# Choosing the rows of a token-dropping feed-forward by ranks counted tile by tile, with statistics of both outcomes kept and the normalising done in two batches

**Trace summary.** The page is one execution under the profiler, slowest core; times in us unless marked ns, Lnnn a source line. Parts: engine busy times, 40 slices in busy tenths (PEclk is TensorE's granted clock), DMA queues, the critical chain, the costliest instruction groups (busy, mean ns, idle before and its releaser), DMA issues. The chain is left out here.

```text
span 2387.1 us, 36951 instructions
## 1 busy us (share of the span) xinstructions
PE 1918.5 (80%) x8782; PEld 1420.5 (60%) x8783; DVE 1022.6 (43%) x2957; ACT 403.9 (17%) x885; POOL 1377.4 (58%) x1444
## 2 busy tenths in 40 slices
PE   2899779999898957878788884389897987869991
PEld 0444347667676645667676662256565776658991
DVE  5422245554455433444344334746563654442224
ACT  0211111111111101222122210111111000013330
POOL 0000077777777737777777760477777777515551
PEclk7899989999999988999999996699999988869996
DMA  9748435445544433333333323333333343412226
GB/s 214 200 136 241 147 112 155 150 136 153 154 151 131 153 125 103 100 99 101 101 101 99 99 84 114 107 104 104 103 102 104 105 120 109 124 57 69 68 69 186
DMA packets 124560, 291.87 MB, mean 122 GB/s; under 512 B 27937, under 2 KB 66139, under 8 KB 117584
## 3 DMA queue, kind: packets, MB, share of 16 engines
q0 software_dynamic: 65376, 178.61, 25.7%
q1 hardware_dynamic: 43770, 70.03, 10.3%
q10 hardware_dynamic: 15328, 42.27, 5.7%
HBM read 218.25 MB, written 72.55 MB: 122 GB/s over the span
## 5 line engine op out<-in xcount | busy, mean ns | idle before, releaser
L334 POOL DMA_INDIRECT whole<-rel_table,row_idx x832 | 828.3, 996 | 300.9 <-issue 288.1
L408 PE MATMUL bank<-whole 128*125 x2700 | 659.6, 403 | 160.2 <-SPq L342 133.2
L408 PEld LDWEIGHTS bank<-whole 128*125 128x125 f32 x2700 | 523.4, 198 | 277.7 <-issue 188.3
L334 POOL DMA_INDIRECT whole<-row_table,row_idx x416 | 412.7, 992 | 136.9 <-issue 121.2
L360 DVE TENSOR_TENSOR whole<-iota_t,dst_of 128x750 f32<-128x750 f32 x225 | 200.0, 938 | 88.0 <-PE bank L408 59.2
L702 PE MATMUL bank<-whole,xts 128*125 128x512 f32 x400 | 177.6, 597 | 6.9 <-POOL xts L579 5.8
L970 PE MATMUL bank<-split 128*125 128x512 f32 (+1 forms) x750 | 170.0, 383 | 1.0 <-DVE split L1016 1.0
L970 PEld LDWEIGHTS bank<-split 128*125 128x125 f32 x750 | 132.7, 186 | 39.7 <-issue 11.6
L579 POOL COPY xts<-xnt 128x250 f32 x25 | 9.7, 395 | 233.4 <-PE bank L702 157.7
L1526 POOL DMA_INDIRECT side<-row,aux x58 | 56.1, 967 | 150.2 <-PE bank L1728 95.5
L702 PEld LDWEIGHTS bank<-whole,xts 128*125 128x125 f32 x400 | 75.2, 189 | 95.6 <-issue 87.0
(11 more groups left out here) (328 smaller groups left out, 2223.1 us busy)
## 6 DMA issues: line engine op xcount, KB each, us to landing
rel_table<-hst SPq DMA_DIRECT2D x25, 896.0 KB
rel_table<-hst ACTq DMA_DIRECT2D x25, 896.0 KB
whole<-in_L_gnn_bases SPq DMA_DIRECT2D x64, 240.0 KB, 8.9
whole<-rel_table,row_idx POOLq DMA_INDIRECT x832, 2.8
whole<-in_L_ffn_W SPq DMA_DIRECT2D x16, 512.0 KB, 7.9
whole<-row_table,row_idx POOLq DMA_INDIRECT x416, 2.8
whole<-done ACTq DMA_DIRECT2D x5, 1120.0 KB
rel_w<-whole SPq DMA_DIRECT2D x64, 64.0 KB, 3.2
```

Source lines behind the costliest of these rows:

```text
L334: e.indirect_dma_start(ring[:, c % SLOTS, 0:DIM], None, g.table, bass.IndirectOffsetOnAxis(ap=row_idx[:, c:c + 1].bitcast(U32), axis=0))\
L408: mm = e.matmul(ps[0:ROWS, 0:g.width], hots[h][:, j, :], ring[:, ds(slot, 1), 0:g.width].rearrange("p a d -> p (a d)"), start=False, stop= ...
```

**Starting point.**

- time, median of 3 runs: 2394.68 us (2391.16 to 2399.12)
- the profiled execution: 2389.08 us, span 2387.1 us
- PE busy: 1918.5 us, 80% of the span
- DVE busy: 1022.6 us, 43%
- POOL busy: 1377.4 us, 58%
- ACT busy: 403.9 us, 17%
- last row transfer of the second gather issued: before 1430 us
- search, update, normalising: about 1448 to 1524 us

**Computes.**

```python
def _L0_ffn_ref(x, attention_mask, wr, br, w1, b1, w2, b2):
    ...
    weights = (jnp.einsum('bsd,do->bso', x, wr) + br)[..., 0]
    k = max(1, int(CAPACITY * s))
    kk = k - 1 if k > 1 else 1
    _, idx = jax.lax.top_k(weights, k)
    sel_idx = idx[:, :kk]
    sel = jnp.take_along_axis(x, sel_idx[:, :, None], axis=1)
    h = jax.nn.gelu(jnp.einsum('bkd,dh->bkh', sel, w1) + b1)
    y = jnp.einsum('bkh,hd->bkd', h, w2) + b2
    w_sel = jnp.take_along_axis(weights, sel_idx, axis=1)
    y = y * w_sel[..., None]
    batch_idx = jnp.arange(b)[:, None]
    processed = jnp.zeros_like(x).at[batch_idx, sel_idx].set(y)
    return processed + x
```

**Patch.** The search is taken out. During the second gather each tile's weights are turned into a row on all partitions (TensorE, copied by ScalarE), and each tile's weights are compared with those of all tiles before it: VectorE writes the comparisons as 0/1 numbers in pieces of up to six tiles and counts them along the row; TensorE sums the same numbers down the partitions with a column of ones, which gives the counts for the earlier rows. A row's rank is the sum of its counts, and the rows of rank below 1561 are selected. For each tile the statistics of the row without (`stat`) and with (`stat1`) the feed-forward result are taken in the gather, and the selection picks between them. Update (VectorE), normalising (ScalarE) and store run in two batches of 20 and 5 tiles; TensorE transposes from `side` itself, and VectorE and ScalarE copy the transposes out. The loops over the tiles are written out. Loads of four experts' weights are issued after the stores of the rows, and the other weights of the second layer when the rows are chosen or after the last feed-forward part; the block of the search is merged into that of the second gather.

```diff
+        WIDE = 6
+        RINGS = 4
+        w_rows = aux[0:ROWS, 0:(TILES - 1) * ROWS]
+        compared = [hst[0:ROWS, a, at:at + WIDE * ROWS // 2].bitcast(BF16) for a, at in ((0, 1024), (0, 1408), (1, 128), (1, 512))]
+        from_own = hst[0:ROWS, 1, 0:ROWS]
+        stat1 = hst[0:ROWS, 1, 1536:1536 + 6 * TILES].rearrange("p (t s) -> p t s", s=6)
+        own_row = bank[6][0:ROWS, 0:ROWS]
+        later_ps = bank[7][0:ROWS, 0:TILES]
+        at_least, own_ge, own_tie, total = rk[:, 0:RINGS, :], rk[:, 4, :], rk[:, 5, :], rk[:, 6, :]
+        BATCHES = ((0, TILES - UNROLL), (TILES - UNROLL, TILES))
+
+        def pieces(t):
+            return [range(a, min(a + WIDE, t)) for a in range(0, t, WIDE)]
+
+        def pieces_before(t):
+            return sum(len(pieces(k)) for k in range(t))
...
+                e.dma_start(row_idx[:, :], src_rec).then_inc(s_idx_in, 16)
+                e.wait_ge(s_chosen, 1)
+                e.dma_start(wq, A["wq1"]).then_inc(s_dw_in, 16)
+                e.dma_start(wo, A["wo1"]).then_inc(s_dw_in, 16)
+                e.dma_start(gnn_w, A["gnn_w"]).then_inc(s_dw_in, 16)
+                e.wait_ge(s_y, TILES + 1)
+                e.dma_start(wkv1, A["wkv1"]).then_inc(s_dw_in, 16)
+                e.dma_start(rowb[0:65:32, 0, :], A["L1_mix_bout"].broadcast_to([3, DIM])).then_inc(s_dw_in, 16)
+                e.dma_start(rowb[0:65:32, 1, :], A["L1_gnn_b"].broadcast_to([3, DIM])).then_inc(s_dw_in, 16)
+                row_groups = row_table.rearrange("(t p) d -> p t d", p=ROWS)
+                for i in range(TILES // UNROLL):
+                    e.wait_ge(s_xn3, (i + 1) * UNROLL)
+                    for a, b in zip(SPLIT, SPLIT[1:]):
+                        e.dma_start(row_groups[a:b, i * UNROLL:(i + 1) * UNROLL, :], side[a:b, i * UNROLL:(i + 1) * UNROLL, :])\
+                            .then_inc(s_row_st, 16)
+                for x in range(LATE, EXPERTS):
+                    load_expert(e, x)
+                e.wait_ge(s_row_st, 32 * (TILES // UNROLL))
+                e.wait_ge(s_dw_in, 160)
...
+                def copy_weights_row(t):
+                    e.wait_ge(s_wrow, t + 1)
+                    e.activation(w_rows[:, t * ROWS:(t + 1) * ROWS], own_row, ACT.Identity).then_inc(s_wbc, 1)
...
                 copy_rows(0)
-                with e.Fori(1, TILES) as t:
+                for t in range(1, TILES):
                     copy_rows(t)
-                    gelus(e.snap(t - 1))
+                    copy_weights_row(t - 1)
+                    gelus(t - 1)
                 gelus(TILES - 1)
+                for t in range(TILES):
+                    e.wait_ge(s_upd, t + 1)
+                    e.activation(side[:, t, :], xres[:, t, :], ACT.Identity, bias=mean[:, t:t + 1], scale=rstd[:, t:t + 1])\
+                        .then_inc(s_xn3, 1)
+                for t in range(0, TILES, 2):
+                    e.wait_ge(s_x3tp, t + 1)
+                    e.activation(xnt[:, :, t * ROWS:(t + 1) * ROWS],
+                                 bank[t % UNROLL][:, 0:KB * ROWS].rearrange("p (k n) -> p k n", k=KB), ACT.Copy)\
+                        .then_inc(s_x3T[0], 1)
...
+                def turn_weights(t):
+                    e.wait_ge(s_wcol, t + 1)
+                    if t:
+                        e.wait_ge(s_own, t)
+                    e.transpose(own_row, wcol[:, t:t + 1].broadcast_to([ROWS, ROWS]), ident[0:ROWS, 0:ROWS]).then_inc(s_wrow, 1)
+
+                def count_later(t):
+                    for p, piece in enumerate(pieces(t)):
+                        n = pieces_before(t) + p
+                        e.wait_ge(s_marked, n + 1)
+                        for k in piece:
+                            mm = e.matmul(later_ps[:, k:k + 1],
+                                          compared[n % RINGS][:, (k - piece[0]) * ROWS:(k - piece[0] + 1) * ROWS],
+                                          one_col[0:ROWS, 0:1], start=False, stop=False, skip_group_check=True)
+                        mm.then_inc(s_summed, 1)
...
                 edges_and_mix(0)
                 e.wait_ge(s_cw_in, 96)
-                with e.Fori(1, TILES) as t:
+                for t in range(1, TILES):
                     edges_and_mix(t)
-                    ffn(e.snap(t - 1))
+                    turn_weights(t - 1)
+                    count_later(t - 1)
+                    ffn(t - 1)
+                turn_weights(TILES - 1)
+                count_later(TILES - 1)
+                e.matmul(later_ps, zeros[0:1, 0:ROWS], zeros[0:1, 0:1].broadcast_to([1, TILES]), start=False, stop=True,
+                         skip_group_check=True).then_inc(s_summed, 1)
                 ffn(TILES - 1)
+                for t in range(TILES):
+                    e.wait_ge(s_xn3, t + 1)
+                    if t >= UNROLL:
+                        e.wait_ge(s_x3T[(t - UNROLL) % 2], (t - UNROLL) // 2 + 1)
+                    for k in range(KB):
+                        mm = e.transpose(bank[t % UNROLL][:, k * ROWS:(k + 1) * ROWS], side[:, t, k * 128:(k + 1) * 128],
+                                         ident[0:ROWS, 0:ROWS])
+                    mm.then_inc(s_x3tp, 1)
...
                     ch(e.tensor_tensor(x, x, xns[0][:, :], ALU.add))
+                    ch.add(e.bn_stats(stat[:, t, :], x))
+
+                def compare_before(t):
+
+                    if t:
+                        e.wait_ge(s_wbc, t)
+                    for p, piece in enumerate(pieces(t)):
+                        n = pieces_before(t) + p
+                        if n >= RINGS:
+                            e.wait_ge(s_summed, n - RINGS + 1)
+                        cols = slice(piece[0] * ROWS, (piece[-1] + 1) * ROWS)
+                        wide = len(piece) * ROWS
+                        e.tensor_scalar(compared[n % RINGS][:, 0:wide], w_rows[:, cols], wcol[:, t:t + 1], None, ALU.is_ge, ALU.add,
+                                        accum_out=at_least[:, p, t:t + 1]).then_inc(s_marked, 1)
+
+                def compare_own(t):
+
+                    e.wait_ge(s_wrow, t + 1)
+                    if t < TILES - 1:
+                        e.wait_ge(s_wbc, t + 1)
+                    w = wcol[:, t:t + 1]
+                    ch.add(e.tensor_scalar(xns[2][:, 0:ROWS], own_row, w, None, ALU.is_ge, ALU.add, accum_out=own_ge[:, t:t + 1]))
+                    ch(e.scalar_tensor_tensor(xns[3][:, 0:ROWS], own_row, w, from_own, ALU.is_equal, ALU.mult))
+                    e.sem_inc(s_own, 1)
+                    ch(e.tensor_reduce(own_tie[:, t:t + 1], xns[3][:, 0:ROWS], AX.X, ALU.add))
 
                 def take_ffn(t):
                     e.wait_ge(s_y, t + 2)
-                    e.tensor_scalar(row(side, t), bank[5][0:ROWS, 0:DIM], wcol[:, ds(t, 1)], None, ALU.mult)\
-                        .then_inc(s_yread, 1)
-
-                build_onehots(e, g2, 0, Chain(e, s_vec, vec[0]))
-                split_biases(e, Chain(e, s_vec, vec[0] + 1))
+                    ch(e.tensor_scalar(side[:, t, :], bank[5][0:ROWS, 0:DIM], wcol[:, t:t + 1], None, ALU.mult))
+                    e.sem_inc(s_yread, 1)
+                    ch(e.tensor_tensor(xns[4][:, :], xres[:, t, :], side[:, t, :], ALU.add))
+                    ch(e.bn_stats(stat1[:, t, :], xns[4][:, :]))
...
+                ch(e.tensor_tensor(from_own, upper[0:ROWS, 0:ROWS], ident[0:ROWS, 0:ROWS], ALU.add))
+                ch(e.memset(rk[:, 0:RINGS, :], 0.0))
+                for t in range(TILES):
+                    if t >= 2:
+                        take_ffn(t - 2)
+                    if t:
+                        copy_x2T(t - 1)
+                    finish_row(t)
+                    if t:
+                        compare_own(t - 1)
+                    compare_before(t)
...
-                for x in range(LATE, EXPERTS):
-                    load_expert(e, x)
...
-                def search(keys, first):
-
-                    ch(e.memset(T, 0.0))
-                    c0 = ch.base + ch.n
-                    with e.Fori(0, 4) as i:
-                        c = Chain(e, s_vec, e.snap(i * 4) + c0)
-                        c(e.tensor_scalar(cand, digits[:, ds(i, 1), :].rearrange("p a j -> p (a j)"), T, None, ALU.add))
-                        e.tensor_tensor(marks, keys.unsqueeze(1).broadcast_to(wide), cand.unsqueeze(2).broadcast_to(wide),
-                                        ALU.is_ge).then_inc(s_mask, 1)
-                        e.wait_ge(s_count, i + (first + 1))
-                        c(e.tensor_reduce(tot16, bank[5][0:ROWS, 0:16 * TILES].rearrange("p (j t) -> p j t", j=16),
-                                          AX.X, ALU.add))
-                        c(e.scalar_tensor_tensor(tot16, tot16, float(TOPK), cand, ALU.is_ge, ALU.mult))
-                        c(e.tensor_reduce(T, tot16, AX.X, ALU.max))
-                    ch.n += 16
-
-                search(hi, 0)
-
-                ch(e.tensor_scalar(z, hi, T, 70000.0, ALU.is_gt, ALU.mult))
```

(163 more changed lines are left out.)

115 lines of the change are left out of this document (1 added, 114 removed).

**Effect.** Faster: a run takes 2.1% less time than it did.

The changed kernel takes 2342.38 us, median of 4 runs (2340.59 to 2344.02), beside 2392.99 us for the kernel before in the same comparison (4 runs): ratio 0.9785, 95% interval 0.9771 to 0.9799, about 51 us faster. The profiled execution after took 2340.59 us with a span of 2338.5 us.

A forecast was written before the change was run, and what follows sets the result against it. GpSimd's row-gather issue paces the second gather, TensorE close behind; behind its last tile nothing overlaps. Terms: -48 (search and statistics path) + 14 (TensorE) + 5 (weights) = -29 us, 2394.7 to 2366 us, range 2346 to 2388.

The forecast's parts named there:

- The forecast of 48 us for this stretch: Behind the second gather's last tile: 81 us become 27, plus about 6 for the last tile's comparisons, 48 us less.
- 27 were forecast: Behind the last sums: update 10 us, two scale computations about 4 each, selection some 2, transposes and copies about 7.
- 6 were: Last tile's comparisons, now ahead of its feed-forward part: about 6 us added.
- the 14 us that the second gather was to give back: Second gather: a transpose and up to 24 one-column products per tile on TensorE cost about 14 us over later tiles.
- 1.6 us of slack a tile: Second gather: TensorE waits 39.0 us for landings, about 1.6 us for each of 25 tiles; late tiles gain some 3.
- The price of a one-column product with its weight load: Second gather, TensorE: bf16 weight load recorded at 0.14 us, f32 loads with products 0.12 us apart; late tile gains some 3 us.
- the forecast's own 0.4 us for the transpose: Second gather: TensorE gets an added transpose of 0.4 us.
- The contention with the experts' weights: Third gather's start: 4 MB of expert weights, formerly loaded under the search, meet the first row gathers, about 5 us.

**Why the prediction was wrong in size and right in direction.**

**The main cause of the gain, as forecast: the search left the path.** In the kernel before, the search ran for 41 us behind the last feed-forward result of the second gather, beside little but loads of weights, and the third gather waited for what follows it, so every microsecond of the search counted. With the search alone left out of the kernel before, the time fell from 2394.4 to 2356.4 us (ratio 0.9848, 0.9826 to 0.9870), and the stretch from the last edge sums of the second gather to the start of the third from 100.2 to 59.6 us. The whole change shortened it to 49.7 us. By the trace the further 10 us come from the pass of statistics that is gone (8.8 us before) and from ScalarE normalising while VectorE updates (the normalising took 10 us behind the update before), less the new work in the stretch; no run separates these. The forecast of 48 us for this stretch was off by 2.5 us, in part by luck: what follows TensorE's last feed-forward product takes 22.7 us where 27 were forecast, and the part ahead of it grew by 7.9 us where 6 were.

**The step that failed: the 14 us that the second gather was to give back.** They were to come from late tiles in which TensorE's work grows by some 3 us, above 1.6 us of slack a tile. The stage became 5.6 us shorter instead, 20 us away from the forecast. One price was wrong and one term was missing:

- *The price of a one-column product with its weight load.* It was taken from the recorded length of one bf16 weight load, 0.14 us, and the spacing of f32 products, 0.12 us. In the trace 23 products take 1.44 us, 0.063 us each, because the loads overlap (23 of them cover 1.46 us). The work of the last tiles grows by 1.5 us, not 3. At 0.063 us the same sum over the late tiles leaves about 1 us in place of 14 (an estimate from that figure and from the forecast's own 0.4 us for the transpose and 1.6 us of slack). That TensorE's slack is small was right: with every product made three times TensorE's waits for landings fell from 37.6 to 15.7 us, GpSimd began to wait for it, and the time rose by 28 us to 2370.6 us.
- *The written-out loops.* The sum had no term for them. In the kernel before with nothing but these loops written out, ScalarE's loads of the tables for its functions (1.28 us each) went from 24 on each of two lines to a single one, TensorE's wait of 19.9 us for the GELUs went with them, its waits for landings of gathered rows grew from 39.0 to 55.7 us, the second gather became 7.5 us shorter and the kernel 7 us faster (ratio 0.9967, 0.9953 to 0.9981). In the changed kernel the waits for landings stand at 37.6 us: the new work used up the slack that the loops gave (the products alone are 18.4 us of TensorE in the gather), and the stage is 2 us longer than with the written-out loops alone (547.0 and 545.1 us). The Trainium skill says in "ScalarE activation tables: per-element evaluation and per-set limits", section "Table sets in the compiler and the runtime", that table loads are placed per block; the loads that vanish with the loops agree with that.

Why a faster TensorE shortens a gather that GpSimd paces isn't shown by a run. The trace offers this: 416 issues at 1.25 us make 520 us, and the stage's issues take 544.1 us before, 537.0 us with the written-out loops and 540.2 us after. The surplus is mostly in issues that take longer than 0.95 us, up to 1.7 us, whose sum above 0.95 us is 22.8, 18.1 and 19.6 us, and in one longer wait of 2.7 us before that is 1.9 us after and absent with the loops alone. That the wait for the GELUs is what made the difference is argued, not shown: bringing the table loads back was tried only with the products made three times. There TensorE waited 15.0 us for the GELUs again, and the time stayed the same (2369.5 and 2370.6 us), but the granted clock was higher than without the loads (0.90 and 0.84 from 1300 to 1448 us). So the cause inside the loops stays open.

**The contention with the experts' weights was over-priced.** The prediction gave 5 us for the 4 MB that now meet the first row gathers. The first tile's sums come 34.5 us after the third gather's start instead of 33.4; with those loads moved behind the third gather 33.9 us, and a time of 2340.1 us that can't be told from 2342.4. Even that 1 us is no more than profiles differ: the kernel before with its loops written out has 34.4 us there, without these loads. By the third tile nothing is left: 72.3 us with the loads early, 72.3 with them late, 72.0 before. No trace shows the 5 us.

**What stays open.** The stages up to the third gather are 56.6 us shorter, the measured time 51 us. The profile after has 8 us more from there to the end (866.2 and 858.2 us), but eight profiles spread over 8.3 us in this part: the kernel with every product made three times has 863.9 us there, the kernel before with its loops written out 862.8, the changed kernel with the late loads 857.9. Nearly 7 of the 8 us arise between the sums of the 16th and the 25th tile, long after the experts' weights are in. Whether the change costs anything there isn't settled. The two batches alone shorten the path by 4.6 us in the trace, and the time with one batch was the same (2342.2 us).

**What to carry to other kernels.**

A search that waits for all data and runs between two stages costs its whole length; counting ranks as the tiles come moves it under a stage that another engine paces, and paid here because the added work stayed below that stage's waits, which the profile lists; three times the products did not. Price many small products by the spacing of a run of them, not by the recorded length of one load. And when loops are written out, look at what else changes in them: here the table loads of ScalarE went, and with them 19 us of TensorE's waits for the GELUs, about as much as the new products took.

**What the runs showed of the hardware.**

- TensorE's granted clock fell where it made one-column products, and not only in long runs of them. Behind 66 in a row the 32 matmuls of an up-projection took 6.79 us; from 1300 to 1448 us the granted clock was 0.84 with the products made three times, so part of that time was at the lower of its two levels (1.2 and 2.4 GHz), against 0.96 in the changed kernel from 1300 to 1420 us. Behind 23 in a row the up-projection took 3.83 us in the changed kernel and 5.26 us in that with one batch. In the changed kernel's last tile TensorE made four runs of six with idle times of 0.4 us and more between them, and the up-projection behind them took 6.58 us at a granted clock of 0.56, where the kernel before had 3.84 us at 1.00:

```profile
1439.51 6.58 PE L1231 MATMUL bank<-xts,whole 128*128 128x125 f32 x32 [0.82 <-DVE xts L1272]
```

  The trace shows no cost of it in time there: the last feed-forward result was ready at 1449.65, and VectorE took it at 1454.68, behind the first batch's update.
- GpSimd's issue of a row gather takes 0.95 us, and mostly 1.3 to 1.7 us beside VectorE's comparison of two operands in SBUF (128x750, 0.94 us): in the second gather of the kernel before, 42 of the 51 issues beside it took 1.3 us or more, and none of the other 365 did. It stays at 0.95 us beside the new comparison with one tensor and an accumulated count (69 issues, 0.96 us at most). In the trace after:

```profile
1396.06 0.95 POOL L338 DMA_INDIRECT whole<-rel_table,row_idx  x1 [0.30 <-PE bank L412]
1397.31 0.95 POOL L338 DMA_INDIRECT whole<-rel_table,row_idx  x1 [0.30 <-issue]
...
1408.57 1.54 POOL L338 DMA_INDIRECT whole<-rel_table,row_idx  x1 [0.31 <-issue]
1410.41 1.40 POOL L338 DMA_INDIRECT whole<-rel_table,row_idx  x1 [0.30 <-issue]
...
1397.22 0.99 DVE L1307 TENSOR_SCALAR_CACHE_REDUCE hst<-aux,wcol 125x750 bf16<-125x750 f32 x1
...
1408.35 2.64 DVE L364 TENSOR_TENSOR whole<-iota_t,dst_of 128x750 f32<-128x750 f32 x3 [0.54 <-DVE iota_t L371]
```

  The Trainium skill states in "SBUF — State Buffer", section "Who interferes with whom", that a VectorE instruction with two inputs in SBUF contends with a GpSimd instruction that reads SBUF, and leaves the form that writes its accumulator out of the contending ones; both agree with these rows.
